# Two-layer graph attention: beta loaded and first-layer rows accumulated by DMA, output rows shared out anew among the engines

### What is the reference?

```python
def layer1(x, adj, W, a, gamma, beta):         # 4 heads of 32
    h = (x @ W).reshape(N, H, D)
    e = leaky_relu(si[:, :, None] + sj.T[None])      # slope 0.2
    attn = softmax(where(adj[:, None, :] > 0, e, NEG_INF), axis=-1)
    out = einsum('nhm,mhd->nhd', attn, h).reshape(N, H * D)
    mu, var = out.mean(-1, keepdims=True), out.var(-1, keepdims=True)
    return gamma * (out - mu) * rsqrt(var + 1e-5) + beta

x = x + layer0(relu(layernorm(x)), adj, ...)
h = relu(layernorm(x))
x = x + layer1(h, adj, W, a, gamma, beta)
```

### Which lines change?

Beta is no longer added by GpSimd. SyncE loads it, repeated for every row, into the buffer of the first-layer rows, and GpSimd issues a DMA that adds those rows to it from DRAM: for the first half ahead of the addition of unit 4 of the last half, for the second half after the last unit. ScalarE takes the first half's square root ahead of its last compare. VectorE makes groups 0 and 1 ahead of the last sums; GpSimd makes groups 2 and 3, from the first of the last sums on. Of the second half VectorE makes group 4 alone and, after ScalarE's normalisation, groups 5, 6 and 7.

```diff
-        VECTOR_GROUPS, POOL_GROUPS, SHARED_GROUPS = (NOG // 2, NOG // 2 + 1), (NOG - 1,), (NOG - 2,)
+        FIRST_GROUPS, POOL_GROUPS, VECTOR_GROUPS, SHARED_GROUPS = (0, 1), (2, 3), (4,), (5, 6, 7)
@@ sync
-            for to, vector in ((gam, gamma), (bet, beta)):
-                sp.dma_start(to, vector.partition_broadcast(P)).then_inc(gb_in, 16)
-            for u in range(2):
-                sp.wait_ge(x1_stored[u], 16 * (NT // 2))
+            sp.dma_start(gam, gamma.partition_broadcast(P)).then_inc(gb_in, 16)
             for g in range(2):
                 sp.wait_ge(cmp_act, (2 * HEADS - 1 + g) * NU)
                 sp.wait_ge(cmp_dve, (2 * HEADS - 1 + g) * DVE_CMPS)
-                sp.dma_start(o_x1_half[g].rearrange("p (t q) d -> p t (q d)", q=2),
-                             x1_dram[:, g * (GB // 2):(g + 1) * (GB // 2)]).then_inc(o_x1[g], 16)
+                sp.dma_start(o_x1_half[g], beta.partition_broadcast(P).unsqueeze(1).to_broadcast([P, GB, D]))\
+                  .then_inc(beta_in[g], 16)
...
@@ gpsimd
+            def add_x1(g):
+                for u in range(2):
+                    pool.wait_ge(x1_stored[u], 16 * (NT // 2))
+                pool.wait_ge(beta_in[g], 16)
+                pool.dma_start(o_x1_half[g].rearrange("p b d -> p (b d)"),
+                               x1_dram[:, g * (GB // 2):(g + 1) * (GB // 2)].rearrange("p t d -> p (t d)"),
+                               accum_op=ALU.add).then_inc(o_x1[g], 16)
             for u in added:
                 h, g, n = u // (2 * NU), u // NU % 2, u % NU
+                if (h, g, n) == (HEADS - 1, 1, 4):
+                    add_x1(0)
                 pool.wait_ge(q_used, u + 3)
                 pool.dma_start(unit_u16[slot(u)], adj_word[:, n, g * HALF:(g + 1) * HALF],
                                accum_op=ALU.add).then_inc(rest_in[slot(u)], 16)
-            pool.wait_ge(gb_in, 32)
-            for n in range(NOG):
-                if n % (NOG // 2) == 0:
-                    pool.wait_ge(o_x1[n // (NOG // 2)], 16)
-                nc.gpsimd.tensor_tensor(o_x1_rows(n), o_x1_rows(n),
-                                        bet[:, :].unsqueeze(1).to_broadcast([P, OG, D]), ALU.add)\
-                    .then_inc(o_xbeta, 1)
-            pool.wait_ge(o_xbeta, NOG)
-            for k, n in enumerate((*range(NOG // 2), *POOL_GROUPS)):
-                pool.wait_ge(o_norm, k + 1)
+            add_x1(1)
+            pool.wait_ge(gb_in, 16)
+            pool.wait_ge(bank_read, (2 * HEADS) * BANKS + 1)
+            for k, n in enumerate(POOL_GROUPS):
+                pool.wait_ge(o_norm, n + 1)
                 nc.gpsimd.tensor_tensor(o_rows(n), o_rows(n), gam[:, :].unsqueeze(1).to_broadcast([P, OG, D]),
                                         ALU.mult).then_inc(o_gam, 1)
...
@@ scalar
+                        if (h, g, jj) == (HEADS - 1, 1, PAIRS - 1):
+                            deviation(0)
                         if at > 0:
                             compare_unit(h, g, jj, 1)
...
+            normalise(0, FIRST_GROUPS + POOL_GROUPS)
+            deviation(1)
+            normalise(1, SHARED_GROUPS)
@@ vector
-                        if (h, g, jj) == (H, 1, 7):
-                            scales(0)
+            def scaled_rows(n):
+                nc.vector.tensor_tensor(o_rows(n), o_rows(n), gam[:, :].unsqueeze(1).to_broadcast([P, OG, D]),
+                                        ALU.mult).then_inc(o_gam_dve, 1)
+            def finished_rows(n, k):
+                dve.wait_ge(o_gam_dve, k)
+                nc.vector.tensor_tensor(o_x1_rows(n), o_rows(n), o_x1_rows(n), ALU.add).then_inc(o_made_dve, 1)
+            scales(0)
             flip_far(H, 1, NU - 2)
             flip_far(H, 1, NU - 1)
+            dve.wait_ge(gb_in, 16)
+            dve.wait_ge(o_x1[0], 16)
+            for k, n in enumerate(FIRST_GROUPS):
+                dve.wait_ge(o_norm, n + 1)
+                scaled_rows(n)
+                finished_rows(n, k + 1)
             sums(H, 1)
...
-            dve.wait_ge(gb_in, 32)
-            dve.wait_ge(o_xbeta, NOG)
+            dve.wait_ge(o_x1[1], 16)
...
-            for n in SHARED_GROUPS:
-                dve.wait_ge(o_norm, NOG // 2 + 1 + SHARED_GROUPS.index(n) + len(POOL_GROUPS))
-                nc.vector.tensor_tensor(o_rows(n), o_rows(n), gam[:, :].unsqueeze(1).to_broadcast([P, OG, D]),
-                                        ALU.mult).then_inc(o_gam_dve, 1)
-                dve.wait_ge(o_gam_dve, n + 1 - NOG // 2)
-                nc.vector.tensor_tensor(o_x1_rows(n), o_rows(n), o_x1_rows(n), ALU.add).then_inc(o_made_dve, 1)
+            for k, n in enumerate(SHARED_GROUPS):
+                dve.wait_ge(o_norm, NOG // 2 + k + 1)
+                made += 1
+                scaled_rows(n)
+                finished_rows(n, made)
```

More of the change, by code:

```diff
@@ L280, in gnn_two_layers @@
         o_x1 = [sem(f"o_x1_{k}") for k in range(2)]
-        o_xbeta = sem("o_xbeta")
+        beta_in = [sem(f"beta_in{k}") for k in range(2)]
         o_norm = sem("o_norm")
@@ L488, in store @@
                              o_x1_rows(n).rearrange("m (t p) d -> m t (p d)", p=2)).then_inc(o_out, 16)
-            for n in range(NOG // 2):
-                sp.wait_ge(o_made, n + 1)
+            for n in FIRST_GROUPS:
+                sp.wait_ge(o_made_dve, n + 1)
                 store(n)
[L493 to L496, removed]
+            for k, n in enumerate(POOL_GROUPS):
+                sp.wait_ge(o_made, k + 1)
                 store(n)
-            for k, n in enumerate((*VECTOR_GROUPS[1:], *SHARED_GROUPS)):
-                sp.wait_ge(o_made_dve, k + 2)
+            for k, n in enumerate(VECTOR_GROUPS + SHARED_GROUPS):
+                sp.wait_ge(o_made_dve, len(FIRST_GROUPS) + k + 1)
                 store(n)
@@ L672, in _, with deviation @@
                 body(t, t % 2, False, True, False)
+            def deviation(g):
+                blk = slice(g * GB, (g + 1) * GB)
+                act.wait_ge(o_aggr, 7 * (g + 1))
+                nc.scalar.activation(std[:, blk], mv[:, blk, 1], ACT.Sqrt, bias=eps[:, :]).then_inc(o_std, 1)
             def compare_unit(h, g, jj, k):
@@ L724, in _, with normalise @@
                             v1_high(act, *V1_STARTS[at - 2])
[L727 to L730, removed]
+            def normalise(g, groups):
                 act.wait_ge(o_bias_made, g + 1)
-                for n in (POOL_GROUPS + SHARED_GROUPS if g else range(NOG // 2)):
+                for n in groups:
                     for B in range(n * OG, (n + 1) * OG):
@@ L1237, in _ @@
             scales(1)
-            dve.wait_ge(gb_in, 32)
-            dve.wait_ge(o_xbeta, NOG)
+            dve.wait_ge(o_x1[1], 16)
+            made = len(FIRST_GROUPS)
             for n in VECTOR_GROUPS:
@@ L1245, in _ @@
                                                           op0=ALU.subtract, op1=ALU.mult)
+                made += 1
                 last.then_inc(o_gam_dve, 1)
-                dve.wait_ge(o_gam_dve, n + 1 - NOG // 2)
+                dve.wait_ge(o_gam_dve, made)
                 for B in range(n * OG, (n + 1) * OG):
```

### Where does the old version spend its time?

How to read it: one execution, slowest core, us unless ns; L and a number is a source line. 1 busy time by engine, 2 the same in 40 slices (tenths; PEclk the granted TensorE clock), 3 DMA queues, 4 the chain that set the end, 5 groups by cost and what they waited for, 6 DMA issues and landing times.

```text
span 715.8 us, 22925 instructions
## 1 busy us (share of the span) xinstructions
PE 618.3 (86%) x9998; PEld 535.4 (75%) x9998; DVE 574.6 (80%) x1043; ACT 517.0 (72%) x479; POOL 122.7 (17%) x150
## 2 busy tenths in 40 slices
PE   0899999999999962999898898997998998999750
PEld 0776666666666642999898898996998987999750
DVE  5884676564664546888999989999989999989988
ACT  1783655555465337999799897998997998997431
POOL 0000010100100110130221212212202302202474
PEclk9999999999999975899999999999999999999985
DMA  7883799998988022673892793866757927938622
GB/s 232 319 298 128 285 383 359 380 349 339 362 308 360 22 76 78 125 151 96 157 205 66 139 208 67 170 154 115 139 136 136 170 83 150 188 89 168 128 87 91
DMA packets 33632, 134.13 MB, mean 187 GB/s; under 512 B 3712, under 2 KB 12800, under 8 KB 24064
## 3 DMA queue, kind: packets, MB, share of 16 engines
q0 software_dynamic: 12672, 46.14, 34.3%
q1 hardware_dynamic: 20000, 86.19, 31.9%
q10 hardware_dynamic: 864, 0.36, 0.2%
HBM read 82.28 MB, written 4.26 MB: 121 GB/s over the span
## 4 chain that ended last, share of the span: by engine, by line
PE 46%; DVE 42%; ACT 5%; issue 4%; DMA 1%; SPq 0%; DVEq 0%; ACTq 0%
PE ps L1340 23%; PE ps L1417 16%; DVE arena_a L1032 9%; DVE arena_a L1023 6%; DVE arena_b L1053 4%; DVE arena_b L1032 4%; PE ps L1298 4%; DVE arena_a L1041 3%; ACT arena_a L684 3%; PE ps L1282 2%; DMA arena_b<-in_x_dram 1%; DVE arena_b L1041 1%; DVE arena_b L1023 1%; DVE arena_b L385 1%; DVE cent_hT L1200 1%
## 5 line engine op out<-in xcount | busy, mean ns | idle before, releaser
L1417 PE MATMUL ps<-arena_b,arena_a 128*128 128x99 bf16 x6144 | 293.7, 209 | 31.1 <-DVE arena_a L1032 25.7
L1417 PEld LDWEIGHTS ps<-arena_b,arena_a 128*128 128x128 fp8e4 x6144 | 282.0, 98 | 37.7 <-issue 17.0
L684 ACT ACTIVATE arena_a<-arena_a,nsj 128x2048 int8<-128x2048 f32 x136 | 263.1, 1994 | 20.3 <-PE ps L1417 19.1
L1340 PE MATMUL ps<-arena_b,adjT 128*128 128x388 bf16 x1024 | 174.4, 327 | 1.5 <-DVE arena_b L834 1.5
L1340 PEld LDWEIGHTS ps<-arena_b,adjT 128*128 128x128 fp8e4 x1024 | 99.0, 97 | 67.8 <-issue 1.8
L1032 DVE TENSOR_TENSOR arena_a<-arena_a,adjT 128x1024 uint32<-128x1024 uint32 x96 | 116.1, 1219 | 15.6 <-ACT arena_a L684 9.8
L570 ACT ACTIVATE adjT<-ps 128x1024 uint16<-128x1024 uint16 x64 | 62.4, 1020 | 84.4 <-PE ps L1298 84.3
L1417 PE MATMUL ps<-arena_b 128*128 128x99 bf16 x2048 | 101.7, 209 | 10.5 <-DVE arena_b L1032 10.2
L536 POOL DMA_DIRECT2D arena_a<-adjT x72 | 64.9, 901 | 261.1 <-PE ps L1417 261.1
L1417 PEld LDWEIGHTS ps<-arena_b 128*128 128x128 fp8e4 x2048 | 95.1, 98 | 11.7 <-issue 5.9
L684 ACT ACTIVATE arena_b<-arena_a,nsj 128x2048 int8<-128x2048 f32 x48 | 93.3, 1995 | 0.2
(11 more groups left out here) (161 smaller groups left out, 464.5 us busy)
## 6 DMA issues: line engine op xcount, KB each, us to landing
arena_a<-in_adj_dram SPq DMA_DIRECT2D x64, 1024.0 KB, 6.9
arena_a<-adjT POOLq DMA_DIRECT2D x72, 512.0 KB, 6.0
arena_a<-si_rows SPq DMA_DIRECT2D x8, 1024.0 KB, 6.9
arena_b<-adjT POOLq DMA_DIRECT2D x16, 512.0 KB, 5.0
arena_b<-in_x_dram SPq DMA_DIRECT2D x4, 512.0 KB, 7.2
arena_b<-in_x_dram SPq DMA_DIRECT2D x16, 128.0 KB, 5.2
x_rows<-arena_b SPq DMA_DIRECT2D x16, 128.0 KB, 2.3
arena_a<-x_rows SPq DMA_DIRECT2D x2, 1024.0 KB, 6.9
```

The source lines that it names most:

```text
L684: last = nc.scalar.activation(unit_i8[slot(u)][:, :, p], srow[g], ACT.Sign, scale=-1.0, bias=nsj[:, h, jj * 4 + 2 * k + p:jj * 4 + 2 * k + ...
L1340: last = nc.tensor.matmul(ps_l0[s % 2][B % 2], adj_f8[:, J // 2, B * P:(B + 1) * P, J % 2], v0[:, J, :], start=(J == 0), stop=(J == NB - 1))
L1417: return nc.tensor.matmul(ps_acc[:, n // 2, at:at + W1], unit_f8[slot(u)][:, n * P:(n + 1) * P, p], v1[:, group].rearrange("q s c -> q (s ...
```

### What were the times without the change?

| | |
|---|---|
| time, median of 3 | 717.03 us (715.88 to 718.68) |
| profiled execution: its time, its span | 717.72 us, 715.8 us |
| busy: PE, DVE, ACT, POOL | 618.3, 574.6, 517.0, 122.7 us |
| the chain that ended last | PE 46%, DVE 42%, ACT 5%, issue 4% |
| TensorE's last matmul ends | about 689.6 us |
| last operation of VectorE ends | 713.27 us |

### What was expected?

VectorE was taken to bound the kernel around the change, slow wherever GpSimd computes beside it. Gains 4.4 - 1.0 + 3.0 + 1.5 = 7.9 us, less 1.4 us of stalls, left 6.5: 717.0 - 6.5 = 710.5 us, range 706.5 to 715.5.

### What happened to the run time?

Change in run time: +4.9%.

The changed kernel takes 753.25 us, median of 4 runs (748.14 to 753.82), against 716.62 us before: a ratio of 1.049, with a 95% interval of 1.044 to 1.054. The profiled execution has a span of 752.0 us.

The account below looks back on a forecast made before the run.

Parts of the forecast that it names:

- strongest way to a slower kernel: Accumulation and 512-byte beta loads hold the adjacency additions back some 10 us, never recovered: 721 us; any slower result had chance 0.07.
- GpSimd's beta additions gone: Without GpSimd adding beta, TensorE's last product ends earlier by 3.05 us of idling plus 1.4 us of slow matmuls: 4.4 us.
- stalls by the accumulating DMA: In GpSimd's queue ahead of the adjacency additions, it makes additions for far units land later: 1.4 us of TensorE stalls charged.
- two groups ahead of the sums: VectorE finishes groups 0 and 1 before the sums, 2.8 us, mostly filling the wait for TensorE's last banks: 1.0 us charged.
- operations behind the sums to the statistics: GpSimd keeps two groups instead of four before the statistics, giving back about 3.0 us of slowed operations behind the sums.
- last groups: The last stretch, from L1243 to the end of L1259, shrinks from 7.95 to 6.4 us: 1.5 us less.
- The 1 MB accumulation: Accumulating DMA in GpSimd's queue ahead of the adjacency additions, taking about 5.6 us at the queue's pace.

### Why was the prediction wrong?

It forecast 710.5 us, and the kernel took 753.25 us.

**The main cause.** Beta is loaded as one row of 512 bytes that 2048 pieces of one DMA all read. They pass as if they were served one after another: 1994 packets in 25 us are 12.5 ns each, 40 GB/s, and the megabyte lands after 28.3 and 30.5 us. With the same pieces spread over 16 copies of the row, 1 KB apart, it landed in 8.9 and 7.7 us and the kernel took 709.38 us; with all reads back on one of those copies it took 755.87 us. So the repeated row costs about 44 us (753.25 - 709.38), or 46 to 49 us if each of the three kernels is set against the kernel before on its own chip (716.62, 718.79 and 716.33 us).

**How it reaches the end.** Two things that TensorE needs do not get past the load. During the first load no packet of instructions arrives for 25 us, and TensorE stops for 17.9 us in the middle of a loop without waits. It goes on about 2 us after the next packet of instructions, and so it does after three other waits of this kind (1.3 us in this kernel, 17.6 and 6.8 us in the one that reads a single copy), so the missing instructions are its likely reason. During the second load the last adjacency addition, issued 0.1 us after it, takes 32.2 us, where such additions took about 5.5 us in the kernel before, and TensorE waits 24.1 us for it. After each hole TensorE starts at the lower clock: 23 matmuls in 2.08 us, where 64 take 3.02 us at full clock and 23 would take 1.09 us, and 64 in 4.26 us. 17.9 + 24.1 + 1.0 + 1.2 = 44.2 us; against the kernel with 16 copies the last matmul ends 45.0 us later (at 730.7 in place of 685.7 us).

**The step that failed.** The prediction gave the load of beta no term in its sum, neither for its own landing nor for what it does to other transfers. It did name the 512-byte loads of beta, with the accumulating DMA, in its strongest way to a slower kernel: additions come some 10 us late, and the time is 721 us. The direction and one of the two victims were right. But the last addition came some 27 us late, the missing instructions were not foreseen, and the reasons given were wrong. It is not the 512 bytes: 2048 different rows of x in pieces of 512 bytes landed in 8.8 and 7.8 us, and that kernel took 709.35 us. It is not the accumulating DMA either, which that kernel issues just the same.

**The rest of the sum.** With 16 copies the terms can be read one by one, in one trace, as the times by which an event comes earlier than in the kernel before.

| step | forecast | measured |
|---|---|---|
| last matmul ends (689.6 to 685.7 us): GpSimd's beta additions gone, less stalls by the accumulating DMA | 4.4 - 1.4 = 3.0 | 3.9 |
| two groups ahead of the sums (sums end at 691.1, then 687.7 us) | -1.0 | -0.5 |
| operations behind the sums to the statistics (700.4, then 693.8 us) | 3.0 | 3.2 |
| last groups (713.3, then 705.0 us) | 1.5 | 1.6 |
| together | 6.5 | 8.2 |

So these mechanisms were priced about right, one of them with some luck. The 1 MB accumulation had been put at 5.6 us; with 16 copies it landed in 12.2 and 10.1 us. Yet TensorE waited only 0.8 us for an addition behind it (1.1 us with beta read in pieces of 8 KB); 1.4 us had been charged. What VectorE gained by GpSimd's absence agrees with the Trainium skill, SBUF — State Buffer, section "Who interferes with whom", by which a VectorE instruction with two SBUF inputs contends with a GpSimd instruction that reads SBUF: the sum of near and far took 1.65 us beside GpSimd and 0.71 us once GpSimd was done.

**What stays open.** Why so little else gets through while such reads are pending: the DMA engines' busy share is 0.2 to 0.4 then. The Trainium skill, DMA: Bandwidth & Descriptors, section "Queues, rings and completion order", has each engine switch between its queues packet by packet; the trace agrees from 623 to 625 us, where an addition issued ahead of the first load and that load moved 90 and 87 packets, and it does not from 695 to 715 us, where the addition behind the second load moved none and the load 1552. The stop is not complete either: with all reads on one copy a packet of instructions came at 703 us, in the midst of the second load. No run separates the path of the reads from the engines' own queues, or one address from a narrow stretch of DRAM. With how few copies, and how far apart, the loss begins was not tried: only one row, 16 copies 1 KB apart and 2048 rows.

### What carries over to other kernels?

Before a broadcast load, count how often each address in DRAM is read, not only bytes and pieces: 2048 reads of one 512-byte row cost 28 to 31 us, and the same pieces from 16 copies 8 to 9. Keep a few copies of a short row in DRAM, or broadcast a row of several KB; the copy costs one small DMA early on. A slow transfer that TensorE does not wait for can still stop it: here by 17.9 us in which no instructions came and by 24.1 us for an addition issued behind the load. A long TensorE gap released by "issue" is a reason to look at the instruction queue's packets in that stretch.

### What was not expected of the hardware?

- Reads of one 512-byte row, 2048 in one DMA, go at about 40 GB/s in total, 12.5 to 13.1 ns each, in an input and in a buffer of the kernel alike (28.3 to 30.9 us for 1 MB).
- While they run, other queues nearly stop: no packet of an addition of 512 KB from 695 to 715 us, though it had been issued 0.1 us after the load, and no instruction packet from 624 to 649 us, where the kernel before had four. An addition issued 0.7 us ahead of such a load landed in 6.0 us, as usual.
- Pieces of 512 bytes are not slow as such: 1 MB of them landed in 7.7 to 8.9 us, one of 8 KB pieces in 7.9 to 10.0 us.
